# Late blocks of a cross-attention rewritten token-major in column tiles, beside a recurrence of 255 steps

## What was changed

In the late blocks, the attention of layer 2 (`MH`) is done token-major throughout. The keys are copied once into a layout with four versions, each masked to the 32 rows of one head, so that a score product contracts over all 128 rows and is column-tiled (32 tokens at a time). The row maximum, negated as a minimum of the scores scaled by -1/2, enters as the bias of tanh. The probabilities are then summed and normalised per token, transposed with the identity in column tiles, copied, and weighed in two pieces. The second key-major product, the transposed maxima and the sum by a product with ones are gone from late blocks. The last block's output projection of layer 1's cross-attention is also cut into pieces. All offsets in `LATER` are different.

```diff
@@ plan
     def block_out(a, s, bias, *o):
-        if a is MH and s:
+        if a is MH and s or a is CA and s == BLOCKS - 1:
             y = work.pieces("b_out", a, s, 0.45, KT, *o, fills=fills)
...
+    def mixed_late(s, h, bias):
+        q = work.pieces("b_queries", a, s, 0.25, 4, h, fills=[(("q", name, s), 1, ("vector", "b_queries", a, 0, s))])
+        q = work.add("vector", "b_queries", a, 0, s, 0.55, q)
+        if s == 1:
+            for p in range(BATCH):
+                masked.append(work.add("pool", "b_masked", a, 0, p, 3.0, context[a, "keys", p], ("tensor", "b_weigh", CA, -1, BLOCKS - 1)))
+        t, copied = q, []
+        for ft in range(KT):
+            for piece in range(2):
+                t = work.add("tensor", "b_scores", a, (ft, piece), s, 0.3, t, *masked,
...
+            m = work.add("vector", "b_maxima", a, ft, s, 0.55, t)
+            used = ("tensor", "b_turn", a, (KT - 1, 3), s - 2) if s > 2 else None
+            for h in range(4):
+                m = work.add("scalar", "b_exps", a, (ft, h), s, 0.3, m, used)
+                if h % 2:
+                    e = work.add("vector", "b_powers", a, (ft, h // 2), s, 1.5, m)
+            e = work.add("vector", "b_shares", a, ft, s, 1.1, e)
+            for h in range(4):
+                e = work.add("tensor", "b_turn", a, (ft, h), s, 0.25, e,
...
+            copied.append(work.add("vector", "b_turned", a, ft, s, 0.65, e))
+        o = work.pieces("b_weigh", a, s, 0.25, KT, *copied, *both("values"), fills=[(("o", name, s), 1, ("vector", "b_outputs", a, 0, s))])
+        return block_out(a, s, bias, work.add("vector", "b_outputs", a, 0, s, 0.45, o))
...
-        t = work.pieces("b_turn_max", a, s, 0.27, KT, *m, fills=fills) if s else work.add("tensor", "b_turn_max", a, -1, s, 0.45, *m, fills=fills)
-                        x = work.add("scalar", "b_exps", a, (i, r, f), s, 0.33, x, used)
-                        e.append(work.add("vector", "b_powers", a, (i, r, f), s, 1.65, x))
@@ GpSimd
+                    def b_masked(a, n, p):
+                        eng.wait_ge(*kT_ready.at((a.name, p)))
+                        eng.wait_ge(*banks.at(("o", CA.name, BLOCKS - 1)))
+                        for h in range(4):
+                            ins = eng.tensor_scalar(keys_of(p)[:, :, h, :], kc[:, p, :, :], mask32[:, h:h + 1], None, ALU.mult)
+                        ins.then_inc(*keys_masked.next(p))
@@ TensorE
+                    def late_scores(a, piece, s):
+                        ft, half = piece
...
+                        out = banks.tile(key)[:, 2 * half * CTX:2 * (half + 1) * CTX]
+                        for c in range(0, P, 32):
+                            mm = eng.matmul(out[c:c + 32, :], qTs(s)[:, ft, c:c + 32], keys_of(c // BT)[:, ft, 2 * half:2 * half + 2, :],
+                                            start=True, stop=True, skip_group_check=True)
...
+                    def b_turn(a, piece, s):
+                        ft, h = piece
...
+                        mm = by_columns(banks.tile(key)[0:CTX, h * P:(h + 1) * P], shares(s)[:, 4 * ft + h, :], ident[:, :], True, True)
...
+                    def late_weigh(a, ft, s):
...
+                        for p in range(BATCH):
+                            for c in range(4):
+                                moving = (4 * ft + c) * P + p * BT
+                                mm = eng.matmul(banks.tile(key)[32 * c:32 * c + 32, ft * P + p * BT:ft * P + (p + 1) * BT],
+                                                vc[:, p, (4 * ft + c) * 32:(4 * ft + c + 1) * 32], shares_t(s)[0:CTX, moving:moving + BT],
+                                                start=True, stop=True, skip_group_check=True)
@@ VectorE
+                        if a is MH and s:
+                            eng.tensor_reduce(bmin[:, s, 4 * i:4 * i + 4], banks.tile(key)[:, 0:4 * CTX].rearrange("p (h n) -> p h n", h=4), X, ALU.min,
+                                              negate=True).then_inc(*min_ready.next((i, s)))
...
                     def b_powers(a, part, s):
-                        e = pts(a, s)[0:CTX, first:first + P]
+                        e = shares(s)[:, 4 * ft + 2 * half:4 * ft + 2 * half + 2, :]
...
+                    def b_shares(a, ft, s):
...
+                        eng.tensor_reduce(total, e, X, ALU.add).then_inc(*powers.next((ft, s, "total")))
+                        eng.reciprocal(share, total).then_inc(*powers.next((ft, s, "share")))
+                        eng.tensor_tensor(e, e, bcast(share.unsqueeze(2), [P, 4, CTX]), ALU.mult).then_inc(*shares_ready.next((ft, s)))
...
+                    def b_turned(a, ft, s):
...
+                        eng.tensor_copy(shares_t(s)[0:CTX, ft * 512:(ft + 1) * 512], banks.tile(key)[0:CTX, :]) \
...
+                        if a is MH and s:
+                            eng.tensor_copy(flat, o[:, 0:D]).then_inc(*banks.released(key, oT_ready_v, (a.name, "b", s)))
+                            return
@@ ScalarE
-                            eng.activation(pts(a, s)[0:CTX, first:first + P], banks.pair(key)[0:CTX, r, f * P:(f + 1) * P], ACT.Tanh, scale=-0.5) \
+                            eng.activation(shares(s)[:, 4 * ft + h, :], banks.tile(key)[:, h * CTX:(h + 1) * CTX], ACT.Tanh,
+                                           bias=bmin[:, s, 4 * ft + h:4 * ft + h + 1]) \
```

More of the change, by code:

```diff
@@ L49 @@
[L49 to L53, removed]
@@ L59 @@
[L59 to L63, removed]
@@ L64 @@
[L64 to L68, removed]
@@ L78 @@
[L78 to L82, removed]
@@ L83 @@
[L83 to L87, removed]
@@ L98 @@
[L98 to L102, removed]
@@ L103 @@
-    "vector probs a2": 1.15, "vector queries a1": -1.4, "vector queries3 None": 0.5, "vector residual a2": 0.41,
-    "vector residual geglu": 1.55, "vector round a2": 0.42, "vector scale3 None": -1.63, "vector shift sa": 1.33,
-    "vector state None": -3.62, "vector turn3 None": 2.51, "vector values a1": -0.13, "vector values a2": 0.32,
+    "clock lag None": 0.15, "clock load x": -3.89, "clock weights a1": -3.27, "clock weights a2": 2.66,
+    "clock weights ca": 1.46, "clock weights mh": -0.52, "pool b_bias lnq": -2.47, "pool b_bias lnq late": 1.51,
@@ new lines @@
+    "pool rstd3 None": 0.31, "pool spread a1": -1.38, "pool spread a2": -10.97, "pool state None": -2.53,
+    "scalar b_drive None": 1.91, "scalar b_exps ca": -1.51, "scalar b_exps ca late": 3.59, "scalar b_exps mh late": -0.02,
+    "scalar b_hidden swiglu": 1.6, "scalar b_hidden swiglu late": -0.18, "scalar b_norm ca_n": 1.84,
+    "scalar b_norm ca_n late": 1.81, "scalar b_norm lnq": -2.48, "scalar b_norm lnu": -0.67, "scalar b_norm mlp_n": 2.92,
+    "scalar b_normalise ca_n": -0.7, "scalar b_normalise ca_n late": -0.14, "scalar b_normalise mlp_n": -0.72,
@@ new lines @@
+    "scalar b_queries ca": 2.1, "scalar b_queries ca late": 1.5, "scalar b_queries mh": -2.15, "scalar b_squares ca_n": 1.04,
+    "scalar b_squares ca_n late": -2.61, "scalar b_squares mlp_n": 0.52, "scalar compose None": 0.43,
+    "scalar context_keys a2": 3.92, "scalar context_keys ca": -4.13, "scalar context_keys mh": 1.43,
+    "scalar convert a2": -4.97, "scalar exp_table None": 3.14, "scalar exps a1": 2.26, "scalar exps a2": -0.21,
+    "scalar exps sa": 0.98, "scalar exps3 None": 0.9, "scalar keys a1": 3.1, "scalar norm ln1": 0.59,
@@ new lines @@
+    "scalar norm ln2": 0.05, "scalar norm lnc": 3.45, "scalar norm sa_n": 0.36, "scalar outputs a1": -0.03,
+    "scalar outputs3 None": -3.92, "scalar queries a1": 3.47, "scalar queries a2": -0.09, "scalar queries sa": 1.16,
+    "scalar queries3 None": -5.02, "scalar silu_table None": -0.27, "scalar squares sa_n": -0.31, "scalar values a1": 1.1,
+    "scalar values ca": 1.77, "scalar values sa": 0.28, "sync chunk drive": -0.24, "sync chunk geglu": -1.07,
+    "sync chunk late": -5.76, "sync load ctx": 13, "sync move None": -1.08, "sync store None": -1.17, "sync turn a1": -2.47,
@@ new lines @@
+    "tensor context_values ca": -6.61, "tensor context_values mh": -0.54, "tensor down geglu": -3.32,
+    "tensor hidden geglu": -1.33, "tensor keys a1": -1.84, "tensor keys sa": -0.84, "tensor kv None": 0.34,
+    "tensor norm ln2": 1.06, "tensor norm ln3": -9.82, "tensor norm lnc": -1.36, "tensor norm sa_n": -2.52,
+    "tensor out a1": -7.24, "tensor out a2": 0.93, "tensor out3 None": 3.38, "tensor queries a2": 1.2,
+    "tensor queries sa": -11.74, "tensor queries3 None": -0.03, "tensor residual_out None": 3.03, "tensor scores a1": -6.19,
@@ new lines @@
+    "tensor scores a2": -6.34, "tensor scores sa": -8.48, "tensor scores3 None": 2.21, "tensor scores_t sa": -0.96,
+    "tensor turn3 None": 0.15, "tensor turn_max sa": -1.9, "tensor weigh a1": -1.66, "tensor weigh a2": -1.3,
+    "tensor weigh3 None": 2.78, "vector b_drive None late": -0.32, "vector b_hidden swiglu": -0.42,
+    "vector b_hidden swiglu late": 0.7, "vector b_maxima ca": 1.59, "vector b_maxima ca late": 1.18,
```

(134 more changed lines are left out.)

73 lines of the change are left out of this document (31 added, 42 removed).

## What the kernel has to compute

```python
# layer 2: 8 heads of 32, 256 tokens, 77 keys
x = _layernorm(builder_state, g1, beta1)
base_n = _layernorm(base_state, g1, beta1)
q, k, v = (heads(q_in, Wq, bq), heads(kv_in, Wk, bk), heads(kv_in, Wv, bv))
scores = jnp.einsum('bhqd,bhkd->bhqk', q, k) * (1.0 / np.sqrt(HD))
attn = jax.nn.softmax(scores, axis=-1)
out = jnp.einsum('bhqk,bhkd->bhqd', attn, v)
...
U = (xn @ W_in.T + b_in) @ Bmat
def step(s, u_t):
    s = jax.nn.silu(s @ A.T) + u_t
    return (s, s)
_, states = jax.lax.scan(step, zeros, U.transpose(1, 0, 2))
```

## Where the time went without the edit

| what | before |
| --- | --- |
| time, median of 3 (lowest) | 457.83 us (454.74 us) |
| profiled execution: span of the slowest core | 452.3 us |
| spans of the 8 cores | 447.7 to 452.3 us |
| TensorE matmuls busy | 391.2 us (86%) |
| VectorE busy | 259.1 us (57%) |
| ScalarE busy | 206.3 us (46%) |
| GpSimd busy | 79.9 us (18%) |
| granted TensorE clock, die 0 / die 1 | 0.977 / 0.977 |
| steps of the recurrence (ScalarE, 64x2) | 255, 167 ns each |
| first and last stretch of 10 us with steps | 280 to 290 us, 420 to 430 us |

### Profiler output for the unedited kernel

One profiled execution on the slowest core, in us unless ns is written; L12 is line 12 of the kernel. 1 busy time (PEld: TensorE's weight loads), 2 busy tenths in 40 slices (PEclk: granted clock), 3 DMA queues, 4 the chain that ended last, 5 costly groups with the idle time before them and its releaser, 6 DMA issues.

```text
span 452.3 us, 16287 instructions; the slowest of 8 cores (447.7 to 452.3 us)
## 1 busy us (share of the span) xinstructions
PE 391.2 (86%) x7118; PEld 277.5 (61%) x7118; DVE 259.1 (57%) x639; ACT 206.3 (46%) x697; POOL 79.9 (18%) x128
## 2 busy tenths in 40 slices
PE   0888867787998999968889999999999999999894
PEld 0665655675786778644678787766676544654442
DVE  0669899895783392293556653377584365210375
ACT  1175858574393424727562422342243343333691
POOL 4424443532242100000100101100300300100001
PEclk9995989988899999999999999999999999999999
DMA  7905445978335200000000000000000000000001
GB/s 223 305 4 106 89 74 127 236 154 199 124 92 160 65 1 1 23 1 2 1 4 4 1 4 4 4 4 4 4 6 4 4 3 3 4 4 4 1 2 47
DMA packets 31574, 23.81 MB, mean 53 GB/s; under 512 B 26486, under 2 KB 28432, under 8 KB 30864
## 3 DMA queue, kind: packets, MB, share of 16 engines
q1 hardware_dynamic: 31360, 21.73, 19.4%
q10 hardware_dynamic: 144, 1.05, 0.8%
HBM read 15.43 MB, written 0.52 MB: 35 GB/s over the span
## 4 chain that ended last, share of the span: by engine, by line
PE 65%; DVE 17%; ACT 8%; issue 4%; DMA 3%; POOL 1%; DVEq 0%; POOLq 0%; ACTq 0%
PE psum L1505 31%; PE psum L1468 6%; PE psum L1510 5%; PE psum L1310 4%; PE psum L1481 3%; PE psum L1319 3%; DVE nmax L1996 3%; ACT work L2504 3%; ACT work L2668 2%; PE psum L1072 2%; PE psum L1404 2%; DMA a_pad<-in_AT 2%; DVE nmp L2014 2%; PE psum L1379 1%; DMA turned_late<-w 1%
## 5 line engine op out<-in xcount | busy, mean ns | idle before, releaser
L1505 PE MATMUL psum<-w_l 128*32 128x128 f32 (+3 forms) x2464 | 112.9, 282 | 1.5 <-issue 1.1
L2650 ACT ACTIVATE scanned<-psum 64x2 f32<-64x2 f32 x255 | 42.7, 167 | 90.2 <-PE psum L1505 89.5
L1505 PEld LDWEIGHTS psum<-scanned,a_pad 128*32 128x32 f32 x1032 | 38.5, 108 | 51.3 <-ACT scanned L2650 45.3
L1505 PEld LDWEIGHTS psum<-w_l 128*32 128x32 f32 x2464 | 63.9, 110 | 4.0 <-issue 2.9
L1505 PE MATMUL psum<-scanned,a_pad 128*32 128x2 f32 (+1 forms) x1032 | 59.7, 182 | 0.7
L1072 PE MATMUL psum<-cw 128*128 128x128 f32 x210 | 35.1, 317 | 20.0 <-DVE sel L1888 12.1
L1072 PEld LDWEIGHTS psum<-cw 128*128 128x128 f32 x210 | 30.2, 219 | 25.7 <-issue 14.5
L2504 ACT ACTIVATE work<-psum,nbias,qs 128x256 f32<-128x256 f32 x64 | 35.3, 570 | 5.4 <-DVE w L2088 3.0
L1240 POOL TENSOR_TENSOR brstd<-bms,half 128x1 f32<-128x1 f32 x16 | 8.9, 555 | 159.9 <-DVE bms L2119 102.6
L1468 PE MATMUL psum<-hT,w_l 128*128 128x256 f32 x128 | 29.3, 383 | 0.0
L1996 DVE TENSOR_REDUCE nmax<-psum 128x4 f32<-128x1024 f32 (+1 forms) x24 | 25.7, 1072 | 2.4 <-PE psum L1363 2.4
(11 more groups left out here) (243 smaller groups left out, 698.3 us busy)
## 6 DMA issues: line engine op xcount, KB each, us to landing
w_l<-in_w_l SPq DMA_DIRECT2D x14, 512.0 KB, 6.4
w_l<-in_w_l SPq DMA_DIRECT2D x3, 1024.0 KB, 12.9
w_l<-in_w_l ACTq DMA_DIRECT2D x1, 1024.0 KB, 6.8
w<-in_w_l SPq DMA_DIRECT2D x1, 1024.0 KB, 5.2
rows<-in_rows SPq DMA_DIRECT2D x1, 768.0 KB, 6.8
x_res<-in_x SPq DMA_DIRECT2D x2, 256.0 KB, 7.2
w_l<-x_res SPq DMA_DIRECT2D x4, 128.0 KB, 4.0
out<-work SPq DMA_DIRECT2D x4, 128.0 KB, 1.8
```

The lines of the kernel that those rows point to most:

```text
L1505: mm = eng.matmul(out[cut], weights[:, cut], moving, start=start, stop=stop, skip_group_check=True)
L2650: eng.activation(G[0:STATE, :, n + 1], zs[s][0:STATE, n, :], ACT.Silu) \
```

## Expected

The recurrence of 255 dependent steps was taken to set the time where the change acts. From 457.8 us, 6.7 us for cutting the attention and 1 us for the new order were subtracted: 450.1 us, range 442 to 458.

## Measured

Run time went up by 1.4%.

The changed kernel took 462.26 us (median of 4 runs, 460.07 to 466.17) against 457.13 us for the kernel before (4 runs). One of these four took 488.05 us in a slower state of the chip, and the ratio leaves it out; the other three lie between 454.74 and 457.83 us. The ratio is 1.0136, with a 95% interval of 1.0076 to 1.0197: slower by 1.4%, some 5 us, which is clear of the noise but less than 2%.

What follows compares the result with a forecast made beforehand.

Steps and rivals of the forecast that it cites:

- uncut parts of the attention: Second cross-attention beside the recurrence: cutting scores, turned scores and weighing gives back 2.2 us in block 2, 6.7 us in three blocks.
- The new order of all tasks: Can shift the first 283 us either way; 1 us of gain allowed, with a spread of several.
- The forecast's way to the other side: Recurrence starts some 12 us later or its steps wait for blocks, and cut pieces lengthen steps: 463 us.
- A time within 2%: Chance 0.53 for the whole kernel, against 0.36 for faster and 0.11 for slower by over 2%.
- the nine pieces that each block has more: Net pieces added per block beside the recurrence; nothing counted, as many steps carry only filler.
- The cut scores and the cut weighing: Pieces of the second cross-attention that should each fit beside a step, where uncut scores made 0.62 us, weighing 1.40 us.
- The reciprocals: On VectorE, 24 of 949 ns become 12 of 1.14 us each: 22.8 us becomes 13.7 us.
- slack: Each late block's chain gets several microseconds shorter, counted as no time gain since no step waits for a block.
- Masking the keys on GpSimd: Lies ahead of the recurrence and should hide.

## Looking back

### Why the prediction was wrong

The change rewrites the attention of the late blocks, the token blocks 1 to 3, which TensorE computes in pieces beside the recurrence, and fits the order of all tasks anew. The main cause of the loss is TensorE's granted clock in the last layer, which is after the 255 dependent steps of the recurrence. The newly fitted order puts fewer pieces ahead of the fourth of that layer's eight score products and spreads the others otherwise, and on seven of eight cores the clock falls there from 2.4 to 1.2 GHz, for some 20 us on the slowest; the stretch takes 37.2 to 39.0 us instead of 30.1 to 30.6 us. With the old order after the last step, and nothing else changed, the changed kernel went from 462.3 to 454.2 us, and that stretch to 29.9 to 30.4 us on all eight cores. With the new order there, one dummy matmul more and ScalarE's table loaded two tasks sooner, the old kernel went from 456.1 to 464.6 us.

- The forecast was 450 us (442 to 458), by 457.8 less 6.7 for uncut parts of the attention and less 1 for the new order. The step that failed is the last: "The new order of all tasks can shift the first 283 us either way; I allow 1 us of gain for it". It looked for the order's effect only ahead of the recurrence, and put the stretch after the last step at no change. There the order cost 8 us, by the clock. The forecast's way to the other side, a start some 12 us later or steps that wait for blocks, gave 463 us and so came close to the time, but by luck: the recurrence starts 1.5 us later by the median and got shorter. A time within 2% had the largest chance, 0.53, but the sum pointed to a gain.
- Ahead of the recurrence the order gave nothing either. The first step starts at 284.5 us (median of the cores) instead of 283.0 us, and on the slowest core at 289.3 instead of 284.8 us, with falls of the clock on five cores between 220 and 275 us that the old kernel has on none. Twelve dummy matmuls there kept the clock at 1.00 on all cores, and with the old order after the last step the kernel took 449.35 us, ratio 0.9866. So the new attention and the new order up to the last step are worth 6 to 7 us once the clock holds. That is near the forecast's 7.7 us, but by other terms: by the medians of the cores the recurrence is 4.4 us shorter and starts 1.4 us sooner. That kernel has twelve dummies more than the one that was forecast, too.
- The gain from cutting the attention was forecast at 6.7 us and came to 3.7 us. The mechanism was right, its size was not. The long waits for the uncut products, of 1.2 to 1.5 us, are gone, but new ones stand in their place. The forecast counted nothing for the nine pieces that each block has more, and these waits come from some of them: transposing the probabilities waits for VectorE, and TensorE has the step behind it. The timeline of all engines in the changed kernel, block 3 (L2291 normalises, L1541 is both the transposition, `ident`, and TensorE's part of a step, `a_pad`, and L2743 is ScalarE's part):

```profile
374.95 0.48 DVE L2291 TENSOR_TENSOR w_l<-w_l,rden 128x308 f32<-128x308 f32 x1
...
375.49 0.41 PE L1541 MATMUL psum<-ident,w_l 128*32 128x128 f32 x6 [0.62 <-DVE w_l L2291]
...
375.73 0.17 PE L1541 MATMUL psum<-scanned,a_pad 128*32 128x2 f32 x2
...
375.99 0.17 ACT L2743 ACTIVATE scanned<-psum 64x2 f32<-64x2 f32 x1 [0.92 <-PE psum L1541]
...
377.76 0.48 DVE L2291 TENSOR_TENSOR w_l<-w_l,rden 128x308 f32<-128x308 f32 x1
...
378.30 0.30 PE L1541 MATMUL psum<-ident,w_l 128*32 128x128 f32 x3 [0.36 <-DVE w_l L2291]
...
378.88 0.17 ACT L2743 ACTIVATE scanned<-psum 64x2 f32<-64x2 f32 x1 [0.74 <-PE psum L1541]
```

  The list has the transposition ahead of a step that was ready; TensorE idles until the normalised probabilities (L2291) are there, and ScalarE waits 0.92 and 0.74 us instead of 0.33 us. Blocks 2 and 3 together lose 0.56 + 0.40 + 0.59 + 0.41 = 2.0 us so. The plan allows 1.5 us for turning tanh into exp, and the trace has 1.65 us from the first to the last of these instructions (375.35 to 377.00 us); for normalising it allows 1.1 us against 1.20 us (377.04 to 378.24 us). That these short estimates put the transposition too early is likely, but was not tried by a run. The Trainium skill ("TensorE: Matmul & The Clock Gate", Part 2, Step-by-step: what each phase is for) says that only weight loads are pulled ahead, and that matmuls stay in program order; the waiting steps agree.

  Three more waits follow behind block 3, of 1.24, 0.84 and 1.19 us between 393 and 402 us on the slowest core. They are 2.3 us over the usual step, where the old kernel has 1.0 us in that stretch on the same core. The first of them:

```profile
393.16 0.22 PE L1541 MATMUL psum<-w_l 128*32 128x32 f32 x2 [0.83 <-issue]
...
393.48 0.17 ACT L2743 ACTIVATE scanned<-psum 64x2 f32<-64x2 f32 x1 [1.24 <-PE psum L1541]
```

  TensorE stands still there for 0.83 us, and the profile shows nothing that it waits for ("issue"); the cause stays open. These 1.3 us more and the 2.0 us of the transpositions make 3.3 us, against 3.0 us that the gain lacks. The twenty-four tanh of late blocks also became longer in sum, 7.5 us for 24 of 128x77 instead of 6.4 us for 24 of 77x128.
- The cut scores and the cut weighing fit beside a step nearly as forecast: a step beside a new score piece waited 0.44 us at most in block 3, and one beside a weighing piece 0.38 us, where the uncut ones made it wait 0.62 and 1.30 to 1.40 us.
- The reciprocals were forecast at 13.7 us and took 13.4 us (12 of 1116 ns), instead of 22.8 us. From the first score product to the last weighing of a late block it is 14.7 us (366.90 to 381.6 us, block 3) instead of 22.5 us (323.5 to 346.0 us, block 2). The forecast took this as slack; that it is worth nothing more was not tried by a run.
- Masking the keys on GpSimd (8 of 674 ns) was forecast to hide, and did: it runs from 267.9 to 273.2 us on the slowest core, GpSimd then idles for 8.4 us, and the first late score product comes at 300.4 us.

### What to carry to other kernels

A scheduler that is fitted anew changes every stretch of a kernel, also those that the edit doesn't touch. Cross the two (new code with the old order of a stretch, and the reverse) before the code is judged: here a gain of 2 to 3 us was hidden under a loss of 8 us that belonged to the order of the 27 tasks that TensorE has after the last step.

Look at the granted clock by stretch and core as soon as one stretch grows on some cores only. A TensorE that is busy in all of a stretch while the same score product takes 1.99 instead of 1.09 us has a slower clock, not more work. Dummy matmuls, which only keep TensorE busy, help only where they can run: one that needs a bank that is still read waits with everything else.

### What the runs showed of the hardware that wasn't expected

A wait of 1.14 us went ahead of a fall of the clock that cost 8 us. On all thirteen cores that fell, in three kernels, the clock fell after this wait, 6.2 to 9.1 us after the start of the last step. Before it fell, TensorE ran score products of 32 rows and column-tiled pieces, and its longest idle time since the last step was that wait. With the order of before, where the wait is 0.71 us, the clock held on all eight cores of each of three profiled kernels. The wait alone doesn't settle it, as a core that held its clock had the same 1.14 us, and that it is the part of the order that matters was not tried alone.

The same program does both. Seven cores fell and one held in the changed kernel, four and four in the old kernel with the new order after the last step, two and six in the changed kernel with seven dummy matmuls more after the last step. With those dummies the time is one of two, some 454 us or 460 to 466 us, and the first was seen in 2 of 10 runs only. One core is enough for the second: in one run of 462.53 us, core 3 needed 460.8 us and no other more than 452.9 us. The Trainium skill ("TensorE: Matmul & The Clock Gate", Part 1, What you observe) tells of a change to full clock whose moment differs from run to run, by 500 ns either way. Here the change goes the other way, and whether it comes at all differs between the cores of one execution, seven to one in the changed kernel.

A fallen clock stayed for some 20 us in the last layer (429.4 to 449.9 us on the slowest core), but only for 3 to 7 us ahead of the recurrence. What made the difference was not tried.
